# First attention of a two-attention transformer block: transposed scores half a sequence later, values in four buffers, another row order with merged loads, a new order list

**Profile.** How to read it: one execution, slowest core, us unless ns; L and a number is a source line. 1 busy time by engine, 2 the same in 40 slices (tenths; PEclk the granted TensorE clock), 3 DMA queues, 4 the chain that set the end, 5 groups by cost and what they waited for, 6 DMA issues and landing times. The chain is left out here.

```text
span 1286.9 us, 27245 instructions
## 1 busy us (share of the span) xinstructions
PE 1008.4 (78%) x7426; PEld 644.6 (50%) x7426; DVE 1046.1 (81%) x4617; ACT 916.2 (71%) x2541; POOL 757.9 (59%) x1486
## 2 busy tenths in 40 slices
PE   2588898888888888986388888888887367777776
PEld 1244444444444444442266666666675245555554
DVE  2578888878888888872589999999995399999996
ACT  1267777777777777765578888888886556666665
POOL 2456656656666666631178888888887134444444
PEclk9589989999999999998599999999999656666667
DMA  6233333333333333320101111111111112222221
GB/s 199 88 107 117 117 101 103 112 98 115 117 118 117 107 112 111 116 85 18 49 22 56 57 57 56 56 57 49 53 48 35 47 53 58 58 58 59 58 58 32
DMA packets 117222, 100.83 MB, mean 78 GB/s; under 512 B 10879, under 2 KB 108624, under 8 KB 117072
## 3 DMA queue, kind: packets, MB, share of 16 engines
q1 hardware_dynamic: 117072, 99.08, 24.9%
HBM read 47.92 MB, written 46.14 MB: 73 GB/s over the span
## 5 line engine op out<-in xcount | busy, mean ns | idle before, releaser
L484 DVE TENSOR_REDUCE nmax<-s_bank 128x2 f32<-128x512 f32 x512 | 334.7, 686 | 84.4 <-PE s_bank L333 82.7
L432 ACT ACTIVATE probs<-st_bank 128x512 f32<-128x512 f32 x512 | 287.4, 599 | 84.8 <-PE st_bank L326 84.5
L326 PE MATMUL st_bank<-q_stack,k_stack 51*128 51x256 bf16 x1024 | 176.4, 277 | 60.2 <-DMA q_stack<-max_rows 29.3
L1010 DVE MATCH_REPLACE8 f_left<-f_top,f_left 128x128 f32<-128x128 f32 x768 | 202.7, 274 | 0.0
L333 PE MATMUL s_bank<-k_stack,q_stack 48*128 48x256 bf16 x1024 | 180.7, 283 | 12.1 <-DMA k_stack<-stack_hbm 9.6
L1006 DVE MAX8 f_top<-f_left 128x8 f32<-128x128 f32 x768 | 164.6, 275 | 0.0
L326 PEld LDWEIGHTS st_bank<-q_stack,k_stack 51*128 51x128 bf16 x1024 | 70.2, 95 | 153.5 <-DMA q_stack<-max_rows 56.7
L360 PE MATMUL pv_bank<-probs,v_aug 128*32 128x256 f32 x2048 | 141.7, 396 | 0.0
L919 ACT ACTIVATE f_e_all<-f_logit,f_neg_top 128x128 f32<-128x128 f32 x256 | 99.8, 398 | 52.5 <-POOL f_neg_top L1088 52.4
L1064 POOL TENSOR_TENSOR f_xb<-x,b_ffn 128x256 f32<-128x256 f32 x64 | 46.6, 729 | 141.6 <-PE f_o_bank L833 139.2
L810 PE MATMUL f_logit_bank<-w_gate,f_xa 65*128 65x256 f32 x256 | 92.7, 497 | 39.9 <-DMA f_xn_f<-xn_hbm 26.7
(11 more groups left out here) (126 smaller groups left out, 2614.6 us busy)
## 6 DMA issues: line engine op xcount, KB each, us to landing
stack_hbm<-parts SPq DMA_DIRECT2D x64, 192.0 KB, 2.1
q_stack<-stack_hbm SPq DMA_DIRECT2D x64, 192.0 KB
k_stack<-stack_hbm SPq DMA_DIRECT2D x64, 192.0 KB
stack_hbm<-parts SPq DMA_DIRECT2D x64, 128.0 KB, 2.1
xn_hbm<-xn SPq DMA_DIRECT2D x64, 128.0 KB, 1.7
xnT_hbm<-xnT SPq DMA_DIRECT2D x64, 128.0 KB, 1.8
f_xnT_f<-xnT_hbm SPq DMA_DIRECT2D x64, 128.0 KB, 2.3
f_xn_f<-xn_hbm SPq DMA_DIRECT2D x64, 128.0 KB, 2.2
```

Source lines behind the costliest of these rows:

```text
L326: st = nc.tensor.matmul(st_bank[:, (k + w) % RING, i, :], k_stack[at:at + ROWS + TOP, w, k // 2, i * P:(i + 1) * P], q_stack[at:at + ROWS ...
L432: nc.scalar.activation(probs[:, k // 2, k % 2].rearrange("p b c -> p (b c)"), st_bank[:, (k + w) % RING].rearrange("p b c -> p (b c)"), AC ...
L484: nc.vector.tensor_reduce(nmax[:, k // 8, :, 1 - k % 2, k // 2 % 4], s_bank[:, k % 2], AX.X, ALU.max, negate=True).then_inc(max_ok, 1)
L1010: nc.vector.match_replace(row(left[:, v], g), top8[:, g, k, :], row(src, g), LOWEST)\
```

**Old kernel.**

| what | value |
|---|---|
| median of three runs | 1289.57 us (1289.5 to 1295.8) |
| profiled execution, its own time | 1288.67 us |
| its span in the trace | 1286.9 us |
| PE (TensorE) busy | 1008.4 us, 78% |
| DVE (VectorE) busy | 1046.1 us, 81% |
| ACT (ScalarE) busy | 916.2 us, 71% |
| POOL (GpSimd) busy | 757.9 us, 59% |

**Computes.**

```
def attn_a(h):                                   # h = layernorm(x), (32, 256, 128); 16 heads of 8
    q, k, v = heads(h @ Wq + bq), heads(h @ Wk + bk), heads(h @ Wv + bv)
    q, k = rope(q), rope(k)                      # turns dimensions 2 to 5 of each head by the token's place
    p = softmax(einsum("bhqd,bhkd->bhqk", q, k) * 8 ** -0.5)
    return einsum("bhqk,bhkd->bhqd", p, v).merge_heads() @ Wo + bo
x = x + attn_a(layernorm(x))
x = x + ffn(layernorm(x));  x = x + attn_b(layernorm(x));  x = x + ffn(layernorm(x))
```

**Change tried.** Each "sm" entry now does the transposed scores of a head that lies eight places further back (function late): entries 0 to 7 do heads 8 to 15 of sequence b - 2, entries 8 to 15 do heads 0 to 7 of sequence b - 1. The values get four buffers in place of three, and the DRAM buffer of the stacks two halves, for even and odd sequences. The rows of queries and keys are ordered by (dimension, parity, pair) in place of (parity, dimension, pair); GpSimd puts the weights and the identity into this order once at the start, a product turns the bias, and the table of the rotation is loaded as a broadcast. A load of a stack then reads slots and dimensions as one merged dimension. ORDER_A is a new list, and the pipeline has one step more.

```diff
@@ -27,9 +27,9 @@
 NGATE = QT * 2
 EPS = 1e-5
 LOWEST = -3.0e38
-RING = 3
+RING, VRING = 3, 4
 FIRST_A, FIRST_F = -2, -1
-STEPS = NSEQ + 5
+STEPS = NSEQ + 6
 
 
 def steps(step, first):
@@ -61,6 +61,12 @@
                 + sum(live(s + later - e[1]) for e in mine[:place]))
 
     return turn
+
+
+def late(b, k):
+
+    c, h = (b - 1, k - NPAIR) if k >= NPAIR else (b - 2, k + NPAIR)
+    return c, c % RING, h
 
 
 class Model:
@@ -116,7 +122,7 @@
         m.qkT = sb("qkT", [P, 2 * SEQ])
 
 
-        m.stack_hbm = dram("stack_hbm", [2, NSLOT, P, SEQ], BF16)
+        m.stack_hbm = dram("stack_hbm", [2, 2, NSLOT, P, SEQ], BF16)
         m.xn_hbm = dram("xn_hbm", [2, NSEQ, P, QT * D])
         m.xnT_hbm = dram("xnT_hbm", [2, NSEQ, P, SEQ])
 
@@ -126,8 +132,11 @@
         m.x_all = ctx.enter_context(nc.semaphore("x_all"))
         m.fills = ctx.enter_context(nc.semaphore("fills"))
 
-        first = [(m.ident, "ident"), (m.w_qkv_a, "w_qkv_a"), (m.rope_a, "rope_a"), (m.b_qk_a, "b_qk_a"),
-                 (m.ident_bf, "ident_bf"), (m.w_o, "w_o")]
+        first = [(m.ident[:], t["ident"]), (m.w_qkv_a[:], t["w_qkv_a"]), (m.ident_bf[:], t["ident_bf"]), (m.w_o[:], t["w_o"]),
+
+                 (m.rope_a[:], t["rope_a"][0:HD * NPAIR].rearrange("(d t) a n -> d t a n", t=NPAIR)[:, 0:1]
+                  .rearrange("d t a n -> d t (a n)").broadcast_to([HD, 2 * NPAIR, 2 * SEQ])),
+                 (m.b_qk_a[:], t["b_qk_a"])]
         tables = [(m.w_conv, "w_conv"), (m.norm_gate, "norm_gate"), (m.w_gate, "w_gate"),
                   (m.w_ffn, "w_ffn"), (m.w_qkv_b, "w_qkv_b"), (m.rope_b, "rope_b"), (m.b_qk_b, "b_qk_b")]
         rows = [(m.b_v_b, "b_v_b"), (m.b_ffn, "b_ffn")]
@@ -140,8 +149,8 @@
             @block.sync
             def _(sp):
                 sp.dma_start(m.x[:, 0:8, :], x_dram[:, 0:8, :]).then_inc(m.x_first, 16)
-                for dst, name in first:
-                    sp.dma_start(dst[:], t[name]).then_inc(m.consts_first, 16)
+                for dst, table in first:
+                    sp.dma_start(dst, table).then_inc(m.consts_first, 16)
                 sp.dma_start(m.b_v_a[:], t["b_v_a"].rearrange("(p o) -> p o", o=1)).then_inc(m.consts_first, 16)
                 sp.dma_start(m.b_o[:], t["b_o"].partition_broadcast(P)).then_inc(m.consts_first, 16)
                 for dst, name in tables:
@@ -220,16 +229,16 @@
 
 
 ORDER_A = [
-    ("rows", 3, 1), ("xnT2", 4, 0), ("scale", -1, 0), ("qk", 0, 0), ("cut", 1, 0), ("read_conv", 4, 0), ("cut", 1, 1),
-    ("read_qk", 0, 0), ("conv", 4, 0), ("ln", -2, 0), ("aggr", -2, 0), ("bn", 4, 0), ("pv", 3, 2), ("sm", 1, 0),
-    ("sm", 1, 1), ("qk", 0, 1), ("read_qk", 0, 1), ("mT", 2, 1), ("read_mT", 2, 1), ("sm", 1, 2), ("sm", 1, 3),
-    ("read_pv", 3, 0), ("pv", 3, 3), ("sm", 1, 4), ("sm", 1, 5), ("read_v", 0, 0), ("read_ctx", 3, 0),
-    ("ctx_scale", 3, 0), ("ctx", 3, 0), ("v", 0, 0), ("rstd", -1, 0), ("sm", 1, 6), ("read_ctxT", 3, 0), ("sm", 1, 7),
-    ("cut_max", 2, 0), ("rstd2", 4, 0), ("ctxT", 3, 0), ("sm", 1, 8), ("proj", 3, 0), ("read_proj", 3, 0),
-    ("xb", 3, 0), ("load", 1, 0), ("load", 1, 1), ("sm", 1, 9), ("stats2", 3, 0), ("sm", 1, 10), ("pv", 2, 0),
-    ("read_mT", 1, 0), ("aggr2", 3, 0), ("mT", 1, 0), ("sm", 1, 11), ("sm", 1, 12), ("cut_max", 2, 1), ("rows", 2, 0),
-    ("read_xnT", -1, 0), ("xnT", -1, 0), ("sm", 1, 13), ("pv", 2, 1), ("scale2", 3, 0), ("sm", 1, 14),
-    ("read_xnT2", 3, 0), ("sm", 1, 15), ("keep", 4, 0),
+    ("qk", 0, 0), ("mT", 2, 0), ("sm", 1, 0), ("rows", 3, 0), ("read_ctxT", 4, 0), ("sm", 1, 1), ("ctxT", 4, 0),
+    ("read_qk", 0, 1), ("cut", 1, 0), ("scale", -1, 0), ("cut", 1, 1), ("qk", 0, 1), ("sm", 1, 2), ("sm", 1, 3),
+    ("pv", 3, 0), ("mT", 2, 1), ("sm", 1, 4), ("proj", 4, 0), ("read_mT", 2, 1), ("rstd2", 5, 0), ("read_proj", 4, 0),
+    ("load", 1, 0), ("sm", 1, 5), ("sm", 1, 6), ("stats2", 4, 0), ("pv", 3, 1), ("aggr2", 4, 0), ("sm", 1, 7),
+    ("ln", -2, 0), ("read_v", 0, 0), ("aggr", -2, 0), ("v", 0, 0), ("sm", 1, 8), ("scale2", 4, 0), ("pv", 3, 2),
+    ("load", 1, 1), ("read_pv", 3, 0), ("sm", 1, 9), ("read_xnT2", 4, 0), ("pv", 3, 3), ("bn", 5, 0), ("xb", 4, 0),
+    ("sm", 1, 10), ("sm", 1, 11), ("read_conv", 4, 0), ("xnT2", 4, 0), ("ctx", 3, 0), ("sm", 1, 12),
+    ("read_xnT", -1, 0), ("rows", 3, 1), ("keep", 5, 0), ("rstd", -1, 0), ("read_ctx", 3, 0), ("conv", 4, 0),
+    ("sm", 1, 13), ("ctx_scale", 3, 0), ("sm", 1, 14), ("read_mT", 1, 0), ("xnT", -1, 0), ("sm", 1, 15),
+    ("cut_max", 2, 0), ("read_qk", -1, 0), ("cut_max", 2, 1),
 ]
 
 DVE_BANK = [("proj", 0), ("qk", 0), ("qk", 1), ("ctx", 0)]
@@ -248,11 +257,12 @@
         def sem(name):
             return ctx.enter_context(nc.semaphore("a_" + name))
 
+        w_qk, b_qk = sb("w_qk", [P, 5, D]), sb("b_qk", [P, 4])
         rest = sb("rest", [P, 2 * SEQ])
         parts = sb("parts", [P, 3, 2 * SEQ], BF16)
         q_stack = sb("q_stack", [P, RING, NPAIR, SEQ], BF16)
         k_stack = sb("k_stack", [P, RING, NPAIR, SEQ], BF16)
-        v_aug = sb("v_aug", [P, RING, QT, NPAIR, 2, VW + HW])
+        v_aug = sb("v_aug", [P, VRING, QT, NPAIR, 2, VW + HW])
         nmax = sb("nmax", [P, 2, QT, 2, 4])
         nmax_rest = sb("nmax_rest", [P, 2, QT, 2, 4])
         nmax_parts = sb("nmax_parts", [P, 2, QT, 2, TOP, 4], BF16)
@@ -297,6 +307,7 @@
         bn_ok = sem("bn_ok")
         kept = sem("kept")
         wide_ok = sem("wide_ok")
+        turned = sem("turned")
 
         with nc.Block() as block:
             @block.tensor
@@ -311,11 +322,11 @@
                     for what, lag, k in ORDER_A:
                         b, v = s - lag, (u - lag) % RING
                         if what == "sm":
-                            c, w = b - 1, (v - 1) % RING
+                            c, w, h = late(b, k)
                             if live(c):
-                                if k % 8 == 0:
-                                    pe.wait_ge(max_in, 16 * 2 * (2 * c + k // 8 + 1))
-                                need(pe, probs_ok, NH * c + k - 2)
+                                if h % 8 == 0:
+                                    pe.wait_ge(max_in, 16 * 2 * (2 * c + h // 8 + 1))
+                                need(pe, probs_ok, NH * c + h - 2)
                             if live(b):
                                 if k == 0:
                                     pe.wait_ge(stack_in, 16 * 4 * (b + 1))
@@ -324,9 +335,9 @@
                             for i in range(2):
                                 if live(c):
                                     st = nc.tensor.matmul(
-                                        st_bank[:, (k + w) % RING, i, :],
-                                        k_stack[at:at + ROWS + TOP, w, k // 2, i * P:(i + 1) * P],
-                                        q_stack[at:at + ROWS + TOP, w, k // 2, :], start=True, stop=True)
+                                        st_bank[:, (h + w) % RING, i, :],
+                                        k_stack[at:at + ROWS + TOP, w, h // 2, i * P:(i + 1) * P],
+                                        q_stack[at:at + ROWS + TOP, w, h // 2, :], start=True, stop=True)
                                     if i == 1:
                                         st.then_inc(st_ps, 1)
                                 if live(b):
@@ -340,9 +351,10 @@
                         if not live(b):
                             continue
                         if (what, k) == ("qk", 0) and b == 0:
+                            pe.wait_ge(turned, 5)
                             pe.wait_ge(wide_ok, 1)
-                            nc.tensor.matmul(dve_bank[:, 0:D], m.b_v_wide[:], m.w_o[:], start=True,
-                                             stop=True).then_inc(dve_ps, 1)
+                            nc.tensor.matmul(dve_bank[:, 0:D], m.b_v_wide[:], m.w_o[:], start=True, stop=True)
+                            nc.tensor.matmul(dve_bank[:, D:D + 4], w_qk[:, 4, :], m.b_qk_a[:], start=True, stop=True).then_inc(dve_ps, 1)
                         if (what, k) in DVE_BANK:
                             need(pe, dve_read, dve_turn(s, lag, what, k))
                         if (what, k) in ACT_BANK:
@@ -359,7 +371,7 @@
                                     pair = 4 * half + j
                                     mm = nc.tensor.matmul(
                                         pv_bank[VW * j:VW * (j + 1), half, :],
-                                        v_aug[:, v, kt, pair].rearrange("p a b -> p (a b)")[:, VW * par:VW * (par + 1)],
+                                        v_aug[:, b % VRING, kt, pair].rearrange("p a b -> p (a b)")[:, VW * par:VW * (par + 1)],
                                         probs[:, pair, par, kt, :],
                                         start=(par == 0 and kt == 0), stop=(par == 1 and kt == QT - 1))
                             if par == 1:
@@ -378,8 +390,7 @@
                         elif what == "qk":
                             pe.wait_ge(act_read, act_turn(s, lag, "xnT") + 1)
```

(36 more changed lines are left out.)

**Effect.** Run time went down by 3.2%.

The changed kernel takes 1249.0 us (1246.5 to 1251.4, four runs) beside 1291.9 us for the kernel before: 0.968 of its time, 95% interval 0.964 to 0.972, or 43 us less. The profiled execution of after took 1247.15 us, its span is 1245.4 us.

The account below looks back on a forecast made before the run. No engine was full in the first attention; TensorE was nearest, busy 14.9 of 16.9 us per sequence, and stood still for maxima's rows and k_stack loads. 1290 - 42 + 11 gave near 1259 us, range 1238 to 1286.

Parts of the forecast that it names:

- the step that was to carry them: First attention: TensorE waits for the sequence's own maxima; scores eight heads later end most of 1.4 us per sequence.
- the reordering at the start: Kernel start: GpSimd reorders four weight blocks and the identity, 1 to 2 us; with product and copy, 4 us.
- half a sequence more of slack: First attention: scores eight heads later give the chain of split, transpose, copy and DMA half a sequence more.
- the whole 42 us per 32 sequences: First attention: predicted total saving from shorter waits of TensorE, 32 x 1.3 = 42 us.
- the ends: Start and end of the first attention: added costs of 4 us and 7 us, 11 together.
- The steady gain: First attention, per sequence: 16.9 us falls to 15.6, just above TensorE's 14.9; 42 us less over 32.
- The way to a slower kernel: Stack loads, three buffers: late exponentials delay loads to 1 us after TensorE wants them; 1333, or about 1300 us.

**Why the time was right and the reason wrong.**

The forecast was 1259 us (1238 to 1286), the measured time 1249.0. The direction and the size came out, but the step that was to carry them, that TensorE waits for the maxima and that late scores end this wait, failed. The size is luck: the merged loads, for which the forecast counted nothing but the reordering at the start, bring the whole gain.

**The main cause is the merged load.** With the merged loads and the row order that they need put alone into the kernel before, it took 1234.6 us beside 1292.6. With the merging alone undone in that kernel, by 16 unused rows between the slots of the DRAM buffer, it took 1298.4 us beside 1294.5. The bytes and the 4 KB rows are the same in both: a load of 192 KB reads 48 rows, described as 6 slots of 8 dimensions each or as one dimension of 48. As 6 x 8 the loads ran at a DMA share of 0.37 to 0.40 of 16 engines, and the last of a sequence landed 5.5 us after the end of its issue (mean over 200 to 500 us in the kernel before; 5.8 with the merging undone); as 48 the share reached 0.97 and the last landed 3.5 us after it. The Trainium skill, in the page "DMA: Bandwidth & Descriptors", section "Why a DMA increments its semaphore by 16 and not by 1", says that a DMA goes to the largest number of engines up to 16 that divides the slowest dimension of both its sides: 6 for 6 beside 48, 16 for 48 beside 48. The traces agree: 0.38 of 16 is six, and the trace records 16 landings for each load of 48 rows but 7 for each of 6 x 8; that the seventh isn't an engine's is not shown.

**Where the failed step lay.** The prediction read TensorE's 15.7 us of waiting for the maxima's rows, and with them 8.8 us of waiting for the loads of k_stack, as a dependence on the maxima, and put half a sequence more of slack as its cure. But the kernel before, with no maximum in its transposed scores and no wait for one, took 1291.0 us beside 1296.4: ScalarE still waited 41.8 us in 300, where it had been 43.5. TensorE waits there for two things, the loads of the next sequence and the rows. The profile named the rows, a small DMA issued behind the loads that lands with them (318.08 and 318.07 us in the trace). The real chain was a circle per sequence through SyncE's queue: first scores, copy of the maxima, their rows, six stores, four loads, landing, next first scores. In one traced sequence that is 2.4 us from the first scores to the issue of the rows, 9.8 to the end of the loads' issue with SyncE's own waits, 5.0 to the landing and 0.2 to the next scores, 17.4 in all; the mean is 16.9 us, while TensorE had 14.9 us of work. With the merged loads alone TensorE no longer waits for their landing: a sequence takes 15.4 us, in which TensorE is busy 96%. The maxima do stand in this circle, by way of SyncE's queue, where it waited 55.8 of 300 us for their copies. Whether taking their rows out of that queue would have served as well is not shown.

**The late scores, the new list and the larger buffers.** The forecast gave them the whole 42 us per 32 sequences. Together, on top of the merged loads, they bring none: first to last maximum takes 491.2 us with the merged loads alone and 491.9 with everything. They cost at the ends. The stretch from the last maximum to the end of the first attention is 37.1 us in place of 29.8, and the first maximum comes at 41.6 in place of 39.7 us. These are 9.2 us, beside 9.5 by which the spans differ (1245.4 and 1235.9). Part of the later start is the larger fill of the values, 5.18 us for four buffers beside 3.90 for three. The share of each of these parts wasn't measured.

**The steady gain and the ends.** The forecast was 1.3 us less per sequence, from 16.9 to 15.6; the sequence now takes 15.4, 49.2 us less for 32. For the ends it gave 11 us: 7 at the end (measured 5.8 against the kernel before, 7.3 against the merged loads alone) and 4 at the start (measured none). The start hides a cost: the merged loads alone bring the first maximum 2.1 us earlier, and the rest of the change takes 1.9 us of that back. The reordering by GpSimd took 1.3 us, at a time when it would have waited for VectorE anyway. So the sum came out ten us too high, and near enough, for the right length of TensorE's work and the wrong cause of its waiting.

**The way to a slower kernel.** The prediction's strongest case was that loads, held back by the late scores, would land too late and give 1300 to 1333 us. (By its own terms the lower figure is 1290 - 42 + 32 + 11 = 1291, not 1300.) A time in this range was measured: the full change with its loads put back to 6 x 8 rows took 1330.1 us, 2.3% more than the kernel before. It didn't come by the way that was described, though: SyncE waited 7.6 of 300 us for exponentials ahead of these loads, and 10.6 in the kernel before. What makes this kernel slower than the one before stays open; with the merged loads it is not. The late scores were fast only with the new list, too: with the old one, shifted by half a sequence, the full change took 1448.7 us, and 1446.9 with SyncE's entries in the new order. What in that list costs so much stays open.

Not tried: the second DRAM buffer by itself, and merged loads with the landing of the old ones but the shorter issue. So of the merged load's two savings it is shown that most of the issue time is not needed: with four small DMAs ahead of the loads the last load's issue ended some 0.5 us later per sequence, of 0.85 us saved, and the kernel took 1236.3 us. That the spread over the engines alone would do is argued from this, the shares and the landing, not run by itself.

**What to carry to other kernels.**

Before trusting the name beside a wait, list every semaphore awaited at that place, and take the suspected one away: here it was one of two that come due together, and the one mostly not named was the cause. Look at the DMA share while a load runs alone: 0.37 where 0.97 was possible meant here that few engines shared the work, and the way the rows are described (48 rather than 6 x 8) may change it with the same bytes. When a change has several parts, run each alone: one part gave 58 us here, the whole 43.

**What the runs showed of the hardware.**

The description of a load's source changed its speed and its issue. With the same 192 KB in 4 KB rows, 6 x 8 rows beside 48 took 0.72 to 0.79 us to issue (1.43 and 1.58 for two), 48 rows beside 48 took 0.39 to 0.43 (0.77 and 0.86); the DMA share was 0.37 to 0.40 at 98 to 143 GB/s in the one, up to 0.97 at 270 GB/s in the other. From the end of a sequence's last issue to its last landing it was 5.5 us in the mean in the one (kernel before) and 3.5 in the other (merged loads alone). Small DMAs of 512 B from one partition took 0.28 us each to issue (1.13 for four).
